# Row stage of a quantized attention block: who adds up the exponentials, who scales the maxima, and who clears the tiles of the next stage

### What is the reference?

```python
def _L0_attn_ref(x, w_qkv, b_qkv, w_proj, b_proj):
    ...
    qkv = fake_quant(x) @ fake_quant(w_qkv) + b_qkv
    qkv = qkv.reshape(B, N, 3, H, hd).transpose(2, 0, 3, 1, 4)   # B=32, N=273, H=12, hd=16
    q, k, v = (qkv[0], qkv[1], qkv[2])
    attn = jnp.einsum('bhnd,bhmd->bhnm', fake_quant(q), fake_quant(k))
    attn = attn * scale
    attn = fake_quant(jax.nn.softmax(attn, axis=-1))
    out = jnp.einsum('bhnm,bhmd->bhnd', attn, fake_quant(v))
    ...
```

### What does the change do?

VectorE no longer multiplies the maxima by the scale; GpSimd does, for each unit. In units 1, 4, 7 and 10 of a sample ScalarE takes the exponential without a row sum, and VectorE adds the tiles up from PSUM two units later, which then releases the banks. GpSimd spreads the left-over queries with one masked multiplication in place of four copies. VectorE copies the sums of a sample at the middle of the next one. The product stage's key and value tiles become one block of memory, allocated earlier, and GpSimd clears a sixteenth of it (899 bf16 elements per partition) in each of the 16 rounds of the row stage, where before it cleared all at the start of the product stage.

```diff
@@ -1235,24 +1237,37 @@
     sc = C["sc"]
     PAIRS = tiles_of_sample()
     NP = len(PAIRS)
+    MID = NP // 2
+    BY_VECTOR = (1, 4, 7, 10)
+    LATER = 2
     col = lambda g, t, j: g * 9 + t * 4 + j
+
+    def columns(pair):
+        c0, w = col(*pair[0]), len(pair)
+        return slice(c0, c0 + 1) if w == 1 else slice(c0, col(*pair[1]) + 1, col(*pair[1]) - c0)
+
     with ExitStack() as ctx:
         m = Mem(nc, ctx, "rw")
         qk = m.sb("qk", [128, 2, 2, 3, NE], BF16)
         qL = m.sb("qL", [128, 2, 3, 4, 32], BF16)
+        block_of = m.sb("block_of", [128, 4], BF16)
         nm = m.sb("nm", [128, 2, 27])
         nb = m.sb("nb", [128, 2, 27])
-        zz = m.sb("zz", [128, 2, 27])
         ps = m.ps("ps", [128, 8, 512])
+        sums = m.sb("sums", [128, 2, 27])
+        zz = [sums[:, s, :] for s in range(2)]
         loaded = [m.sem(f"loaded{s}") for s in range(2)]
         left_ready = [m.sem(f"left_ready{s}") for s in range(2)]
         scored = [m.sem(f"scored{n}") for n in range(4)]
         maxed = m.sem("maxed")
 ...
@@ -1272,26 +1287,28 @@
                 pool.wait_ge(zeroed, 1)
                 pool.wait_ge(weights_maxed, 1)
                 pool.partition_all_reduce(C["gwmax"][:, :], C["wmax"][:, :], 128, RMAX)
-                chain = Chain(pool, pchain)
+                pool.wait_ge(mask_set, 2)
                 with pool.Fori(0, B // 2) as it:
-                    chain.loop(it, 6)
                     for s in range(2):
-
-                        pool.wait_ge(loaded[s], it * 16 + 16)
-                        for j in range(4):
-                            ins = pool_copy(pool, qL[32 * j:32 * j + 32, s, :, j, 0:L], qk[32 * j:32 * j + 32, s, 0, :, 256:N],
-                                            C["one"][32 * j:32 * j + 32, :])
-                            if j < 3:
-                                chain(ins)
-                        ins.then_inc(left_ready[s], 1)
-                        pool.wait_ge(left_ready[s], it + 1)
-                    for s in range(2):
-
-                        n = 14 * s + 13
-                        pool.wait_ge(summed[n % 4], it * 7 + (n // 4 + 1))
-                        pool_copy(pool, C["nmax"][:, bass.ds((it * 2 + s) * 27, 27)], nm[:, s, :], C["one"][:, :]).then_inc(kept[s], 1)
-                        pool_copy(pool, C["zsum"][:, bass.ds((it * 2 + s) * 27, 27)], zz[:, s, :], C["one"][:, :]).then_inc(kept[s], 1)
-                chain.end(B // 2)
+                        for p, pair in enumerate(PAIRS):
+                            n, at = NP * s + p, columns(pair)
+
+                            pool.wait_ge(maxed, it * (2 * NP) + (n + 1))
+                            pool.tensor_tensor(nb[:, s, at], nm[:, s, at], sc[:, ALPHA:ALPHA + 1].to_broadcast([128, len(pair)]),
+                                               ALU.mult).then_inc(biased, 1)
+                            if (s, p) == (0, 1):
+
+                                ones = C["one"][:, 0:1].to_broadcast([128, PRODUCT_TILES // 16])
+                                pool.tensor_tensor(C["tiles"][:, bass.ts(it, PRODUCT_TILES // 16)], ones, ones, ALU.subtract)
+                            if p == 3:
+
+                                pool.wait_ge(loaded[s], it * 16 + 16)
+                                pool.tensor_tensor(qL[:, s, :, :, 0:L], qk[:, s, 0, :, 256:N].unsqueeze(2).to_broadcast([128, 3, 4, L]),
+                                                   block_of[:, :].unsqueeze(1).unsqueeze(3).to_broadcast([128, 3, 4, L]), ALU.mult
+                                                   ).then_inc(left_ready[s], 1)
+
+                        pool_copy(pool, C["nmax"][:, bass.ds((it * 2 + s) * 27, 27)], nm[:, s, :], C["one"][:, :]
+                                  ).then_inc(nm_kept[s], 1)
 ...
@@ -1317,6 +1334,13 @@
 
             @block.vector
             def _(v):
+                v.memset(block_of[:, :], 0.0).then_inc(mask_set, 1)
+                v.wait_ge(mask_set, 1)
+                for j in range(4):
+                    ins = v.memset(block_of[32 * j:32 * j + 32, j:j + 1], 1.0)
+                ins.then_inc(mask_set, 1)
+                v.memset(zz[1], 0.0).then_inc(zz_set, 1)
+                v.wait_ge(zz_set, 1)
 ...
@@ -1324,18 +1348,33 @@
                                 ).then_inc(weights_maxed, 1)
                 with v.Fori(0, B // 2) as it:
                     for s in range(2):
-                        v.wait_ge(kept[s], it * 2)
+                        v.wait_ge(nm_kept[s], it)
                         for p, pair in enumerate(PAIRS):
                             n = NP * s + p
-                            bank = 2 * (n % 4)
-                            c0, w = col(*pair[0]), len(pair)
-                            at = slice(c0, c0 + 1) if w == 1 else slice(c0, col(*pair[1]) + 1, col(*pair[1]) - c0)
+                            bank, w = 2 * (n % 4), len(pair)
                             v.wait_ge(scored[n % 4], it * 7 + (n // 4 + 1))
-                            v.tensor_reduce(nm[:, s, at], ps[:, bank:bank + w, 0:N], AX.X, ALU.max, negate=True
+                            v.tensor_reduce(nm[:, s, columns(pair)], ps[:, bank:bank + w, 0:N], AX.X, ALU.max, negate=True
                                             ).then_inc(maxed, 1)
-                            v.wait_ge(maxed, it * 28 + (n + 1))
-                            v.tensor_scalar(nb[:, s, at], nm[:, s, at], sc[:, ALPHA:ALPHA + 1], None, ALU.mult
-                                            ).then_inc(biased, 1)
+                            if p - LATER in BY_VECTOR:
+
+                                u = p - LATER
+                                bank_u = 2 * ((n - LATER) % 4)
+                                v.wait_ge(exp_done, it * (2 * len(BY_VECTOR)) + (s * len(BY_VECTOR) + BY_VECTOR.index(u) + 1))
+                                v.tensor_reduce(zz[s][:, columns(PAIRS[u])], ps[:, bank_u:bank_u + 2, 0:N], AX.X, ALU.add
+                                                ).then_inc(summed[(n - LATER) % 4], 1)
+                            if p == MID:
+
+                                tail = NP * (1 - s) + BY_VECTOR[-1]
+                                v.wait_ge(summed[tail % 4], it * 7 + (0 if s == 0 else tail // 4 + 1))
+                                if s == 0:
+                                    v.wait_ge(summed[(2 * NP - 1) % 4], it * 7)
+                                    v.tensor_copy(C["zsum"][:, bass.ds(it * 54, 27)], zz[1]).then_inc(zz_kept[1], 1)
+                                else:
+                                    v.wait_ge(summed[(NP - 1) % 4], it * 7 + ((NP - 1) // 4 + 1))
+                                    v.tensor_copy(C["zsum"][:, bass.ds(it * 54 + 27, 27)], zz[0]).then_inc(zz_kept[0], 1)
+                v.wait_ge(summed[(2 * NP - 1) % 4], B // 2 * 7)
+                v.wait_ge(summed[(NP + BY_VECTOR[-1]) % 4], B // 2 * 7)
+                v.tensor_copy(C["zsum"][:, B * 27:(B + 1) * 27], zz[1])
 
             @block.scalar
             def _(act):
@@ -1344,16 +1383,36 @@
                 act.preload_act_table(ACT.Exp)
                 with act.Fori(0, B // 2) as it:
                     for s in range(2):
-                        act.wait_ge(kept[s], it * 2)
+                        act.wait_ge(zz_kept[s], it + s)
                         for p, pair in enumerate(PAIRS):
                             n = NP * s + p
                             bank = 2 * (n % 4)
-                            act.wait_ge(biased, it * 28 + (n + 1))
+                            act.wait_ge(biased, it * (2 * NP) + (n + 1))
                             for c, t in enumerate(pair):
                                 i = col(*t)
-                                ins = act.activation(ps[:, bank + c, 0:N], ps[:, bank + c, 0:N], ACT.Exp,
-                                                     bias=nb[:, s, i:i + 1], scale=alpha, accum_out=zz[:, s, i:i + 1])
-                            ins.then_inc(summed[n % 4], 1)
+                                scores = ps[:, bank + c, 0:N]
+                                if p in BY_VECTOR:
+                                    ins = act.activation(scores, scores, ACT.Exp, bias=nb[:, s, i:i + 1], scale=alpha)
+                                else:
+                                    ins = act.activation(scores, scores, ACT.Exp, bias=nb[:, s, i:i + 1], scale=alpha,
+                                                         accum_out=zz[s][:, i:i + 1])
+                            ins.then_inc(exp_done if p in BY_VECTOR else summed[n % 4], 1)
+
+
+def product_tiles(C):
+
+    at, tiles = 0, []
+    for shape, names in (((2, 4, 3, NE), "s j g n"), ((2, 3, 4, 32), "s g j n"), ((2, 2, 8 * (128 + DH)), "s t c"),
+                         ((2, 2, 4 * (64 + DH)), "s t c"), ((2, 3 * 192), "s c")):
+        size = math.prod(shape)
+        sizes = dict(zip(names.split(), shape))
+        tiles.append(C["tiles"][:, at:at + size].rearrange(f"p ({names}) -> p {names}", **sizes))
+        at += size
```

(41 more changed lines are left out.)

### Where does the old version spend its time?

How to read it: one execution, slowest core, us unless ns; L and a number is a source line. 1 busy time by engine, 2 the same in 40 slices (tenths; PEclk the granted TensorE clock), 3 DMA queues, 4 the chain that set the end, 5 groups by cost and what they waited for, 6 DMA issues and landing times. The chain is left out here.

```text
span 2122.5 us, 38199 instructions
## 1 busy us (share of the span) xinstructions
PE 1527.6 (72%) x10869; PEld 1144.6 (54%) x10869; DVE 1531.2 (72%) x3460; ACT 1203.2 (57%) x3150; POOL 379.0 (18%) x701
## 2 busy tenths in 40 slices
PE   4888378888888844657544444442899986999968
PEld 3888367777777733545311111110555555888858
DVE  3788634655555656868899999998888885888841
ACT  2354223333322302226599999996899984777741
POOL 6011100000000010001111111114466650111100
PEclk9898668888888966889855555555899997999986
DMA  8565400000000002227611111111233326222210
GB/s 175 135 188 163 140 4 1 9 9 9 0 9 9 9 19 78 79 77 222 197 32 32 32 32 39 32 32 33 81 102 97 99 83 193 74 73 73 73 31 3
DMA packets 101623, 147.43 MB, mean 69 GB/s; under 512 B 14399, under 2 KB 83986, under 8 KB 101336
## 3 DMA queue, kind: packets, MB, share of 16 engines
q1 hardware_dynamic: 99440, 144.74, 24.1%
q0 software_dynamic: 1536, 1.90, 0.5%
q10 hardware_dynamic: 608, 0.31, 0.1%
HBM read 97.72 MB, written 49.17 MB: 69 GB/s over the span
## 5 line engine op out<-in xcount | busy, mean ns | idle before, releaser
L1354 ACT ACTIVATE rw_ps<-rw_ps,rw_nb 128x273 f32<-128x273 f32 x864 | 405.6, 924 | 5.3 <-DVE rw_nb L1337 5.3
L1354 ACT ACTIVATION_READ_ACCUMULATOR rw_ps<-rw_ps,rw_nb 128x1 f32 x864 | 391.0, 671 | 0.0
L1334 DVE TENSOR_REDUCE rw_nm<-rw_ps 128x2 f32<-128x546 f32 x448 | 313.5, 700 | 12.6 <-PE rw_ps L1311 7.1
L1311 PE MATMUL rw_ps<-rw_qk 32*128 32x273 bf16 x768 | 155.3, 404 | 198.1 <-ACT rw_ps L1354 186.8
L1643 ACT ACTIVATE pr_e<-pr_ps 128x819 f32<-128x819 f32 x288 | 234.0, 854 | 35.3 <-PE pr_ps L1587 26.5
L1311 PEld LDWEIGHTS rw_ps<-rw_qk 32*128 32x128 bf16 x768 | 39.6, 100 | 313.8 <-ACT rw_ps L1354 290.3
L1719 DVE TENSOR_SCALAR pr_p<-pr_e 128x822 bf16<-128x822 f32 x288 | 174.5, 648 | 26.8 <-ACT pr_e L1643 15.8
L307 PE MATMUL im_psx<-im_weff,im_xt 120*128 120x193 f32 x784 | 145.0, 351 | 8.2 <-DMA im_xt<-in_xcol 7.1
L1587 PE MATMUL pr_ps<-pr_q,pr_k 128*128 128x273 bf16 x768 | 140.1, 285 | 11.7 <-DMA pr_q<-kept_QK 11.2
L307 PEld LDWEIGHTS im_psx<-im_weff,im_xt 120*128 120x128 f32 x784 | 143.1, 207 | 8.9 <-DMA im_xt<-in_xcol 7.3
L2026 PE MATMUL out_ps<-fin_w2h,out_hh 128*112 128x192 f16 x468 | 116.0, 248 | 6.2 <-DVE out_hl L2152 6.2
(11 more groups left out here) (372 smaller groups left out, 3647.9 us busy)
## 6 DMA issues: line engine op xcount, KB each, us to landing
im_xt<-in_xcol SPq DMA_DIRECT2D x49, 480.0 KB, 9.5
kept_QK<-qk_qko SPq DMA_DIRECT2D x32, 411.0 KB, 2.7
rw_qk<-kept_QK SPq DMA_DIRECT2D x32, 411.0 KB, 3.3
pr_k<-kept_QK SPq DMA_DIRECT2D x128, 51.4 KB, 1.8
pr_q<-kept_QK SPq DMA_DIRECT2D x32, 205.5 KB, 2.5
qz_yt<-kept_Y SPq DMA_DIRECT2D x32, 204.8 KB
out_hin<-kept_H SPq DMA_DIRECT2D x26, 252.0 KB, 3.1
out<-out_out SPq DMA_DIRECT2D x26, 252.0 KB
```

The costliest lines, as they stand in the source:

```text
L1311: ins = pe.matmul(ps[:, bank + c, 0:N], qk[r, s, 0, g, t * 128:(t + 1) * 128], qk[r, s, 1, g, 0:N], start=True, stop=True)
L1334: v.tensor_reduce(nm[:, s, at], ps[:, bank:bank + w, 0:N], AX.X, ALU.max, negate=True).then_inc(maxed, 1)
L1354: ins = act.activation(ps[:, bank + c, 0:N], ps[:, bank + c, 0:N], ACT.Exp, bias=nb[:, s, i:i + 1], scale=alpha, accum_out=zz[:, s, i:i + 1])
```

### How fast was the old version?

| what | us |
|---|---|
| median of 3 runs | 2127.92 (2126.46 to 2127.99) |
| the profiled execution | 2124.34, span 2122.5 |
| row stage, stretch 1054 to 1462 of the span | 408.00; ACT busy 405.44, DVE 379.58, PE 187.64, POOL 47.51, granted TensorE clock 0.50 |
| between the stages, 1462 to 1492 | 30.00; DVE busy 25.16, POOL 22.92, ACT 5.89 |
| GpSimd's clearing of the product stage's tiles: keys; left keys; values a; values b; left values | 5.58; 0.74; 3.94; 1.51; 1.06; keys start at 1464.07, values a at 1470.50 |
| first exponential of the row stage, and last row sum read | starts at 1054.91; starts at 1461.72 |

### Did it help?

New time over old: 0.9959, so close to no change.

The changed kernel took 2118.74 us (median of 5 runs, 2115.28 to 2119.85) against 2127.92 us (2122.96 to 2128.92) for the kernel before. The ratio is 0.9959 with a 95% interval of 0.9944 to 0.9973, so it is faster by about 9 us, 0.4%.

What follows compares the result with a forecast made beforehand. The prediction took ScalarE to bound the row stage, with VectorE close behind. It summed -23 us (row stage), +3 us (first bias) and -7 us (start of the product stage) to about -27 us: 2101 us, range 2082 to 2119.

Steps and rivals of the forecast that it cites:

- What an exponential without a row sum costs: Row stage, ScalarE: 0.32 us against 0.47 us with the sum, 0.15 us saved on each of 256, about 38 us at most.
- The waits between the engines: Row stage: evenly loaded engines wait for each other and GpSimd's clearing sometimes holds up a bias, 15 us put on that.
- The loads themselves: Row stage: VectorE about 362 us in all, with scaling gone and 128 adds gained, against 365 us for ScalarE.
- The first bias: Start of the row stage: it must follow the all-reduce, which ends at 1057.90; 3 us lost.
- The start of the product stage: Two VectorE operations of 3.77 and 3.67 us should take 0.2 and 0.8 us without the clearings, saving 6 to 7 us.
- The way in which it would have been slower: Row stage: longer loop exceeds four units' time, 0.94 us a unit instead of 0.91, about 2137 us; chance of slower 0.04.

### Why was the prediction right in its direction and wrong in its size?

The prediction said 2101 us, 27 us less than before, in a range of 2082 to 2119. The kernel took 2118.7 us, at the very end of that range, and became faster by 9 us, a third of what was forecast.

**Main cause of the measured outcome.** The kernel is faster because ScalarE, which bounds the row stage, no longer takes 256 of 864 row sums. With all row sums taken by ScalarE again, and all else as changed, it took 2129.4 us, ratio 1.0014 to the kernel before; with the sums on VectorE the ratio is 0.9959. It is faster by so little for three reasons. GpSimd, which now makes every bias, shows nothing for 7.22 us after an all-reduce, so the row stage starts 11 us later; with the all-reduce replaced by a plain operation the kernel took 2105.04 us, ratio 0.9899. Each row sum that ScalarE drops saves 0.092 us and not 0.15 us. And new pauses in the row stage take back two thirds of that saving, most of it behind the clearings on GpSimd. The move of the clearings is no part of the gain: in the profiles it costs the row stage 11.7 us and saves 6.8 us behind it.

**What an exponential without a row sum costs: the step that failed most.** The prediction put it at 0.32 us against 0.47 us, from an activation of 336 elements of another stage that was followed by the next after 0.37 us, so 38 us saved on 256 of them. The trace after shows 0.371 us against 0.464 us: 0.092 us saved on each, 23.7 us in all, 14 us short. The 336-element activation was a copy with no bias from a tile, and it read and wrote SBUF; the exponentials read their bias from a tile, and read and write PSUM. The trace before had a nearer row two lines further on, a GELU of 336 elements that takes its bias from a tile and reads PSUM:

```profile
1864.55 0.53 ACT L1942 ACTIVATE out_act_out<-out_ps,fin_b 128x336 f32<-128x336 f32 x1
1864.97 0.85 ACT L1951 ACTIVATE out_hh<-out_act_out 128x336 f16<-128x336 f32 x2
```

It was followed by the next after 0.42 us, in other places of that stage after up to 0.44 us. With the 0.05 us taken off that the prediction took off for 63 elements less, this gives an estimate of 0.37 to 0.39 us, where 0.371 us was measured. So the scaling by elements was sound and the row was the wrong one. A copy from PSUM of the same 336 elements without a bias tile was followed after 0.35 us (1824.74 to 1825.09), so what made the difference there was not the read from PSUM; the bias tile is the likely cause, but GELU and copy differ in the function too, and no run changed the bias alone. The Trainium skill, page "ScalarE: Activation LUTs", section "What ACT_TABLE_LOAD costs", says that each pointer operand of one value per partition, such as a bias, adds about 93 ns to an activation with constants. The figures of that section of the Trainium skill would give an estimate of 0.413 us for these exponentials (186 + 0.833 x 273 + 93 - 93 ns of overlap), and the trace has 0.371 us; the measurement decides.

**The waits between the engines: right in size.** The prediction took off 15 us, in one lump, for two evenly loaded engines and for the clearing. A round of two samples takes 24.89 us, and 38 exponentials at 0.464 and 16 at 0.371 us account for 23.6 us of it, so there are 1.3 us of pauses: 0.74 behind the clearing, 0.32 at the change of sample, 0.17 at the change of round, and smaller ones. Before, the one pause of a round was 0.34 us. Over 16 rounds that is about 15 us more. The size of the lump is in part luck, as its larger part is the clearing, for which the prediction had only "sometimes holds up a bias": the hold-up came in every round. The clearing took 1.69 us of GpSimd, the estimate had been 1.7; putting it back shortened the row stage by 11.7 us. So it takes back 11.7 us where it saves 6.8 us at the start of the product stage: with the clearing put back the kernel took 2113.9 us, ratio 0.9943 (0.9928 to 0.9958), which by the times alone is not clear of the changed kernel's 0.9959 (0.9944 to 0.9973). The loads themselves were forecast at 362 us for VectorE and 365 us for ScalarE (405.6 less 38 would be 368); VectorE was busy for 369.8 us and ScalarE for 386.4 us of the 397.5 us of the row stage.

**The first bias: the second step that failed.** The prediction put 3 us on it, since the all-reduce ends at 1057.90 and the first exponential had started at 1054.91. It started at 1066.12. What was left out is that GpSimd is silent after the all-reduce too, for 7.22 us. The profile before showed 6.90 us of "issue" between the all-reduce and the first copy of the left-over queries at 1064.80; it cost only 1.65 us of ScalarE's time there, since ScalarE needed those queries late, and the prediction passed it over. The Trainium skill, page "GPSIMD Engine Reference", section "Instruction dispatch", says that the first call to a freshly loaded GpSimd kernel also pays a load of about 6 us that has no visible instruction in the profile. The trace has gaps of that kind, 7.57 us before the all-reduce and 7.22 us after it, and without the all-reduce neither is there; that they are such loads is not shown.

**The start of the product stage: right.** The prediction gave 6 to 7 us for two VectorE operations that ended just as GpSimd's clearings did. They fell from 3.77 and 3.67 us to 0.22 and 0.73 us, and the way from the last exponential to the first rounding from 32.9 to 25.1 us, 7.8 us. The two operations are 6.5 us of it. Another 1.0 us comes from elsewhere: the first reduction of the product stage starts 1.8 us after the last exponential, before 2.8 us. With the clearings back the two operations took 3.77 and 3.68 us again and the way was 31.9 us.

**The way in which it would have been slower** (a loop of scores, maximum, bias, exponential and late sum that exceeds four units' time, so that a unit costs 0.94 us rather than 0.91) did not come about as a rule: a unit took 0.89 us on average. But at the change of sample, after the sum of unit 10, it did: 0.32 us inside a round and 0.17 us between two rounds. With unit 9 summed in its place both pauses were gone and the kernel took 2112.51 us, ratio 0.9939 (0.9927 to 0.9951).

Taken together: the start cost 11 us and not 3, the row stage gave 9.3 us and not 23, and the product stage gave 7.8 us where 7 were forecast.

### What carries over to other kernels?

When a chain gets a new engine, look in the profile before at all idle time of that engine that is put down to "issue", and not only at how long its operations take: idle time that cost little there can lie on the path now. Price an instruction by a row with the same kinds of operands and the same destination, and not by the number of elements alone. Work that is moved out of a gap into the shadow of a busy engine is free only while the engine that does it owes nobody an answer: here one operation of 1.69 us, on an engine with a bias due every 0.9 us, cost 11.7 us over 16 rounds. And look for pauses from start to start: where the records of an engine overlap, a view of its idle time can miss them.

### What did the runs show of the hardware?

- GpSimd has about 7 us of "issue" idle time on each side of the all-reduce at the start of the row stage (7.57 and 7.22 us in the changed kernel, 7.16 and 6.90 us before), and both gaps go when the all-reduce goes. After an earlier all-reduce of the kernel before, at 943.73, a memory set started at 946.02, and it was the first multiplication behind it, at 954.94, that had 8.39 us of "issue" in front of it.
- A row sum taken along with an exponential of 273 elements costs ScalarE 0.092 us; the same sum of two such tiles takes VectorE 0.73 us. The sums move from the busier engine at a poor rate of exchange (0.73 us for 0.18 us), which pays here because VectorE had room. That it would not pay with the scaling left on VectorE is likely, as VectorE was busy for 379.6 of 408.0 us before, but no run shows it.
- Two VectorE operations between tiles of SBUF took 3.77 us and 3.67 us beside a memory set on GpSimd and 0.22 us and 0.73 us without it, while the 15 maxima that VectorE took from PSUM wholly within one of GpSimd's clearings of the row stage (a subtraction there, not a memory set) kept their 0.72 us.
